# Residual and bias sums of tiles 0 to 5 formed inside PSUM and copied out by ScalarE, with new positions for the side work

### Which function is being tuned?

```python
def _L0_attn_ref(x, ...):                 # a Mamba block, then a small feed-forward block
    h = _mamba(x, ...)                    # projections, conv of 4 taps, silu, softplus, scan over 16 states,
                                          # gate by silu(z), out projection (512 -> 256)
    h = _ln(h + x, ln1_w, ln1_b)          # first sum of the change: residual
    f = jnp.einsum('bld,ed->ble', h, ffn_w1) + ffn_b1
    f = jnp.where(f >= 0, f, SLOPE * f)
    f = jnp.einsum('ble,de->bld', f, ffn_w2) + ffn_b2
    return _ln(f + h, ln2_w, ln2_b)       # second sum of the change: bias ffn_b2 (h is already added in PSUM)
...
xn = _layernorm(x, axis=-1)
x = x + _L0_attn_ref(xn, ...) + _L0_ffn_ref(xn, ...)   # the second: 8 gelu experts, the top 2 kept per token
```

### Which lines change?

For tiles 0 to 5 the residual is added by TensorE: after the out projection it transposes the 2 blocks of xnT of each tile into the same PSUM accumulation. For the same tiles the bias ffn_b2 is the first product of the second layer's accumulation, an identity matrix times the bias rows. VectorE's six sums of 128x512 (L1180, L1187) are taken out; six copies of ScalarE from PSUM to h1 stand in their place. Tiles 6 and 7 keep VectorE's sums. Every position in SLOT that is not fixed is given anew. GpSimd's accumulating DMA names its slice by the number of tiles, which is the same slice as before.

```diff
 SLOT = {
...
-    "pe_out": ((56.89292,), (141.5648, 115.01869)),
+    "pe_out": ((62.33025,), (111.89855, 42.81704)),
...
-    "pe_f2": ((84.58769, 69.90006), (177.36464, 152.48141, 180.36851, 162.23739)),
+    "pe_f2": ((85.23084, 47.95303), (174.45865, 161.96589, 179.14226, 175.06735)),
...
-    "dve_res1": ((74.58573,), (148.19505, 157.36583)),
-    "dve_stat1": ((5.53441, 3.7679), (113.06374, 100.15432, 112.38547)),
-    "dve_res2": ((92.09747,), (180.84252, 187.29356)),
-    "dve_stat2": ((54.35882, 75.87221), (166.27613, 133.95237, 130.14114)),
+    "dve_stat1": ((75.72599, 45.34682), (157.42749, 153.92118, 42.26962)),
+    "dve_stat2": ((95.05407, 64.31378), (182.56571, 189.50045, 186.86343)),
...
+    "act_res1": ((72.21761,), (146.11853, 154.43756)),
+    "act_res2": ((92.9058,), (175.87906, 199.36817)),
 }
...
             def project_out(j, bank, n):
                 for g in range(G):
                     t = pe.matmul(bank[:, n * DM:(n + 1) * DM], yT[:, g, j % J * P:(j % J + 1) * P],
-                                  wout_s[:, g, :], start=(g == 0), stop=(g == G - 1))
+                                  wout_s[:, g, :], start=(g == 0), stop=(j in TILES[LAST] and g == G - 1))
+                if j not in TILES[LAST]:
+                    for kk in range(K):
+                        t = pe.matmul(bank[:, n * DM + kk * P:n * DM + (kk + 1) * P], xnT[:, kk, j * P:(j + 1) * P], ident[:, :],
+                                      is_transpose=True, start=False, stop=(kk == K - 1))
                 return t
...
             def second_layer(j, bank, n):
 
                 r = slice(j % J * P, (j % J + 1) * P)
+                if j not in TILES[LAST]:
+                    pe.matmul(bank[:, n * DM:(n + 1) * DM], ident[:, :], fb2_s[:, :], start=True, stop=False)
                 for m in range(F):
-                    pe.matmul(bank[:, n * DM:(n + 1) * DM], fT[:, m, r], f2_s[:, m, :], start=(m == 0), stop=False)
+                    pe.matmul(bank[:, n * DM:(n + 1) * DM], fT[:, m, r], f2_s[:, m, :],
+                              start=(j in TILES[LAST] and m == 0), stop=False)
...
             def post():
                 for k in range(LAST):
-                    res_at, stat_at = row("dve_res1", k), row("dve_stat1", k)
-                    for p in pairs(k):
-                        yield next(res_at)
-                        w.wait_ge(s_omm, p + 1)
-                        w.wait_ge(s_wrc, 1)
-                        if p >= J // 2:
-                            w.wait_ge(s_out[p - J // 2], 16)
-                        w.wait_ge(s_xn, k + 1)
-                        dve.tensor_tensor(h1[:, duo(p), :], halves(side_ps, DM), xn[:, 2 * p:2 * p + 2, :], ALU.add).then_inc(s_res1, 1)
-                    yield from stats(2 * k, k, stat_at)
...
+                    yield from stats(2 * k, k, row("dve_stat1", k))
+                    yield from stats(2 * k + 1, k, row("dve_stat2", k))
                 yield from late()
...
+            def take_sums():
+                for k in range(LAST):
+                    for p, at in zip(pairs(k), SLOT["act_res1"][k]):
+                        yield at
+                        w.wait_ge(s_omm, p + 1)
+                        w.wait_ge(s_wrc, 1)
+                        if p >= J // 2:
+                            w.wait_ge(s_out[p - J // 2], 16)
+                        act.activation(h1[:, duo(p), :], halves(side_ps, DM), ACT.Copy).then_inc(s_res1, 1)
+                    for p, at in zip(pairs(k), SLOT["act_res2"][k]):
+                        yield at
+                        w.wait_ge(s_f2mm, p + 1)
+                        w.wait_ge(s_h1tr, turns_before(k + 1))
+                        w.wait_ge(s_hn, 2 * k + 1)
+                        act.activation(h1[:, duo(p), :], halves(side_ps, DM), ACT.Copy).then_inc(s_res2, 1)
+
```

More of the change, by code:

```diff
@@ L33 @@
 SLOT = {
[L34 to L40, removed]
@@ L41 @@
-    "pe_turn_y": ((69.6979, 71.34333), (140.22805, 142.05164, 144.1674, 151.62395)),
-    "pe_out": ((56.89292,), (141.5648, 115.01869)),
-    "pe_turn_h": ((77.2461,), (160.99693, 162.51456)),
-    "pe_f1": ((77.75039, 81.00744), (161.75415, 166.27237, 171.03334, 172.4865)),
-    "pe_f2": ((84.58769, 69.90006), (177.36464, 152.48141, 180.36851, 162.23739)),
-    "pe_cent": ((19.64197,),),
-    "pe_route": ((17.54143,), (103.69187,)),
-    "pe_m1": ((23.74829, 26.12612, 27.03352, 29.12357, 31.68666, 42.4598, 47.05678, 52.0647), (103.61316, 106.31711, 108.03205, 110.38834, 112.74196, 113.8335, 115.24158, 117.27324)),
@@ L49 @@
[L49 to L53, removed]
+    "pe_turn_x": ((2.83626, -60), (-36.18902,)),
+    "pe_in": ((4.35635, -27.79726, 11.02014, 13.84935), (64.73115, 73.4005)),
@@ new lines @@
+    "pe_x": ((21.72591, -39.91365, -40.31042, -39.83222), (82.02173, 69.28318, 76.6282, 48.44226)),
+    "pe_dt": ((27.57176, 28.64308, 31.56978, 33.49103), (83.81396, 85.32877)),
+    "pe_skip": ((44.22171, 47.61742, 49.15136, 51.35466), (87.76992, 101.20083)),
+    "pe_turn_c": ((59.98653,), (103.93492,)),
+    "pe_z": ((0.18761, 3.29798, 4.96307, 9.79433, 14.26859, 12.72126, 66.94474, 68.83933),),
+    "pe_turn_y": ((69.88854, 71.48635), (140.54238, 142.23808, 147.23005, 150.52259)),
+    "pe_out": ((62.33025,), (111.89855, 42.81704)),
@@ new lines @@
+    "pe_turn_h": ((76.84257,), (160.54624, 162.62295)),
+    "pe_f1": ((77.75408, 80.26529), (153.09633, 167.53209, 170.3359, 172.1028)),
+    "pe_f2": ((85.23084, 47.95303), (174.45865, 161.96589, 179.14226, 175.06735)),
+    "pe_cent": ((18.08702,),),
+    "pe_route": ((-30.05468,), (103.5181,)),
+    "pe_m1": ((22.72411, 26.68114, 28.15386, 29.10957, 32.91721, 42.22075, 47.99425, 53.11285), (96.07032, 106.54833, 108.17451, 110.67488, 112.35155, 113.50934, 115.49639, 119.74539)),
+    "pe_gate": ((24.29163,), (125.82407,)),
@@ L54 @@
+    "pe_m2": ((74.1552, 77.59856, 30.68456, 61.9164, 89.12307, 89.48733, 91.31212, 86.69527), (182.89544, 181.88492, 185.83268, 188.44087, 193.11067, 195.71016, 201.51518, 229.38838)),
+    "act_turn_x": ((0.63629, -32.77873), (61.20211,)),
+    "act_in": ((3.93421, 4.49015, 10.09969, -21.70346), (67.06374, 74.5696)),
+    "act_begin": ((-8.86539, -35.86901, -19.32529, -54.73989),),
     "act_silu": ((12.45,), (75.96,)),
-    "act_skip": ((11.44695, -8.80408, 20.19731, 12.13726), (79.39052, 40.75269, 82.1511, 23.19801)),
@@ L56 @@
-    "act_keep": ((-4.09258,), (60.12555,)),
-    "act_dt": ((26.11208, 32.23373, 32.88078, 34.00857), (85.88054, 88.7766)),
+    "act_skip": ((2.92323, 10.4649, 22.35133, 21.84767), (78.97088, 17.26249, 81.50429, 2.77824)),
+    "act_keep": ((-44.47936,), (16.6329,)),
+    "act_dt": ((27.01546, 30.98523, 32.96232, 34.00857), (86.9569, 88.38929)),
     "act_soft": ((34.01,), (88.9,)),
-    "act_yin": ((42.05793, 46.31919, 48.06714, 52.84445), (96.16859, 97.37484)),
-    "act_z": ((-1.85252, 1.62424, 6.74566, 8.74, 12.10884, 31.44599, 65.70104, 68.05139),),
@@ L61 @@
[L61 to L67, removed]
@@ L68 @@
-    "act_gate": ((54.16514,), (124.09895,)),
-    "act_gelu": ((56.01,), (124.5,)),
[L70 to L73, removed]
-    "dve_res1": ((74.58573,), (148.19505, 157.36583)),
@@ L106 @@
-    "pool_fill": ((-48.24294, -17.45808, -42.18066, -53.82092, -5.914, -48.78795, -33.10313),),
-    "pool_rows": ((-7.67658, -5.34561),),
-    "dve_sum_up": ((4.39235, 9.49318, 13.11709, 8.90148, 14.49646, -5.88258, 17.24464, 19.25164, -6.31517, 21.26265, 25.02306, 22.37907, 35.47412, -0.41773, 39.47622, 25.34071, 38.96264, 33.24655, 26.89872, 43.8264, 15.11566, 26.43643, 51.82224, 36.57539, 57.83945, 33.58943, 59.59746, 64.24339, 39.89719, 24.28625, 33.86875, 68.5685), (70.9685, 37.896, 75.92074, 60.33121, 80.73172, 51.91905, 84.21403, 68.73944, 90.09979, 90.47255, 95.90593, 46.29038, 97.46312, 94.74014, 99.64634, 65.09407, 103.69237, 103.09544, 107.89322, 97.83728, 111.85983, 65.95915, 116.91243, 114.29998, 119.9969, 86.20377, 123.18758, 83.07644, 125.52353, 120.62828, 135.65573, 94.25436), (137.21118, 123.7999, 139.54193, 134.98066, 142.14548, 136.84987, 149.81673, 140.78155, 153.75631, 144.26511, 157.49315, 158.36324, 158.88638, 160.85805, 162.79647, 158.51145, 167.65817, 161.10552, 172.80519, 158.58664, 155.9314, 178.86221, 148.34159, 185.41015, 103.86196, 190.55943, 153.50591, 156.82468, 146.44354, 196.5465, 162.57624, 199.07536)),
+    "act_yin": ((41.84816, 46.16316, 29.81974, 52.81654), (96.34632, 102.01173)),
@@ new lines @@
+    "act_z": ((-3.59407, 0.73449, 6.07309, 8.91751, 11.17224, 32.83652, 66.97933, 67.38325),),
+    "act_yT": ((68.65888, 65.97394), (138.98042, 90.1262, 146.28833, 132.04258)),
+    "act_norm1": ((75.05086,), (156.99106, 19.98487)),
+    "act_h": ((53.71137,), (158.49072, 159.9103)),
+    "act_f1": ((77.84337, 82.92438), (162.03205, 165.36313, 169.41784, 159.6686)),
+    "act_norm2": ((104.07683,), (222.21333, 130.38879)),
+    "act_gex": ((12.7114,), (113.34351,)),
```

(82 more changed lines are left out.)

### What did one profiled run look like?

The page is one execution under the profiler, slowest core; times in us unless marked ns, Lnnn a source line. Parts: engine busy times, 40 slices in busy tenths (PEclk is TensorE's granted clock), DMA queues, the critical chain, the costliest instruction groups (busy, mean ns, idle before and its releaser), DMA issues.

```text
span 328.2 us, 3953 instructions; the slowest of 8 cores (320.2 to 328.2 us)
## 1 busy us (share of the span) xinstructions
PE 272.5 (83%) x1214; PEld 190.5 (58%) x1214; DVE 279.5 (85%) x435; ACT 220.5 (67%) x415; POOL 226.1 (69%) x172
## 2 busy tenths in 40 slices
PE   1899978999683979999998999965469769999994
PEld 0654435345353658877886645544357554788893
DVE  2589998599989899968998898998998999999524
ACT  3468869688979767897967777769835466542140
POOL 3236700775796999887869988988579778676101
PEclk9999997799897888888888888866568869999999
DMA  6916781032004353465366386546463245310100
GB/s 152 280 37 63 232 246 65 11 59 37 33 0 98 102 120 68 98 136 120 61 134 116 75 162 130 98 99 119 92 91 52 44 69 106 103 33 2 64 3 32
DMA packets 16646, 29.90 MB, mean 91 GB/s; under 512 B 1656, under 2 KB 9152, under 8 KB 16368
## 3 DMA queue, kind: packets, MB, share of 16 engines
q1 hardware_dynamic: 14320, 21.25, 29.4%
q0 software_dynamic: 2304, 8.39, 13.2%
HBM read 20.03 MB, written 1.21 MB: 65 GB/s over the span
## 4 chain that ended last, share of the span: by engine, by line
PE 46%; DVE 24%; issue 12%; ACT 10%; DMA 4%; POOL 3%; SPq 0%; POOLq 0%; DVEq 0%; ACTq 0%
DVE hrows L1031 13%; PE hT L698 11%; PE moe_ps L1010 8%; PE moe_ps L989 5%; DVE y L1044 5%; PE side_ps L858 4%; PE side_ps L880 3%; PE pre_ps L721 3%; DMA win_s<-in_win 2%; ACT dA L1308 2%; DMA y<-moving 2%; PE side_ps L872 2%; POOL bu L1593 2%; PE pre_ps L716 2%; PE moe_ps L979 1%
## 5 line engine op out<-in xcount | busy, mean ns | idle before, releaser
L1593 POOL TENSOR_TENSOR bu<-xs,bbc 128x1024 f32<-128x1024 f32 x62 | 151.4, 2485 | 19.4 <-DVE hrows L1031 17.8
L1031 DVE TENSOR_TENSOR_SCAN hrows<-dA,carry,bu 128x512 f32<-128x512 f32 (+1 forms) x119 | 112.9, 996 | 2.2 <-ACT dA L1308 2.1
L698 PE MATMUL hT<-small_s,hrows 128*128 128x128 f32 x512 | 88.0, 315 | 29.0 <-DVE y L1044 13.9
L1308 ACT ACTIVATE dA<-dt,small_s 128x256 f32<-128x256 f32 (+1 forms) x173 | 89.9, 543 | 32.2 <-DVE hrows L1031 31.8
L698 PEld LDWEIGHTS hT<-small_s,hrows 128*128 128x128 f32 x512 | 68.5, 160 | 60.8 <-DVE hrows L1031 20.3
L1044 DVE SCALAR_TENSOR_TENSOR y<-hT,cT,y 128x512 f32<-128x512 f32 x96 | 68.3, 738 | 15.7 <-PE hT L698 14.7
L989 PE MATMUL moe_ps<-xnT,m_s 128*128 128x512 f32 x64 | 35.7, 687 | 0.9 <-ACT hid L1564 0.6
L1031 DVE TENSOR_TENSOR_SCAN hrows<-dA,bu 128x256 f32<-128x256 f32 x54 | 33.3, 671 | 1.1 <-ACT dA L1308 1.0
L1010 PE MATMUL moe_ps<-m_s,hid 128*128 128x256 f32 x128 | 32.6, 408 | 0.0
L1010 PEld LDWEIGHTS moe_ps<-m_s,hid 128*128 128x128 f32 x128 | 26.1, 206 | 4.0
L1472 ACT ACTIVATE moving<-hT,cT 128x512 f32<-128x512 f32 x32 | 20.9, 681 | 4.9 <-PE hT L698 4.7
(11 more groups left out here) (202 smaller groups left out, 393.7 us busy)
## 6 DMA issues: line engine op xcount, KB each, us to landing
y<-moving POOLq DMA_DIRECT2D x16, 512.0 KB, 5.1
bbc<-bc_rows SPq DMA_DIRECT2D x16, 256.0 KB, 3.9
grow<-g_rows SPq DMA_DIRECT2D x16, 256.0 KB, 4.1
bbc<-bc_rows SPq DMA_DIRECT2D x30, 128.0 KB, 4.7
m_s<-in_m SPq DMA_DIRECT2D x2, 1024.0 KB, 12.0
win_s<-in_win SPq DMA_DIRECT2D x2, 512.0 KB, 9.1
f_s<-in_f SPq DMA_DIRECT2D x2, 512.0 KB, 6.8
xres<-in_x SPq DMA_DIRECT2D x1, 1024.0 KB, 14.1
```

The costliest lines, as they stand in the source:

```text
L698: t = pe.transpose(hT[i % NHT][:, g * P:(g + 1) * P], hrows[:, (q * G + g) % (GROUPS * G), at:at + P], ident[:, :])
L1031: dve.tensor_tensor_scan(hrows[:, s % (GROUPS * G), 0:W[k]], dA_tile(s), bu_tile(i)[:, r, :], carry[:, n, g:g + 1] if k else 0.0, ALU.mult ...
L1308: act.activation(dA_tile(s), dt[:, g, held(k)], ACT.Exp, scale=nega[:, g, n:n + 1]).then_inc(s_dA, 1)
L1593: pool.tensor_tensor(bu_tile(i), xs[:, blk, held(k)], b_row(q).unsqueeze(1).to_broadcast([P, n, W[k]]), ALU.mult).then_inc(s_bu, 1)
```

### How fast was the old version?

| Quantity | Before |
| --- | --- |
| time, median of 3 runs (lowest to highest) | 338.27 us (332.89 to 340.22) |
| the profiled execution: own time, span of its slowest core | 329.96 us, 328.2 us |
| busy in that span: PE, DVE, POOL, ACT | 272.5, 279.5, 226.1, 220.5 us |
| the chain that ended last, by engine: PE, DVE, issue, ACT | 46%, 24%, 12%, 10% |
| spans of the cores, lowest to highest | 320.2 to 328.2 us |
| granted clock, median of die 0 and of die 1 | 0.922, 0.862 |

### Did it help?

The kernel now needs 1.1% more time.

| Quantity | Before | After |
| --- | --- | --- |
| time, median (lowest to highest) | 335.58 us (331.25 to 340.22), 4 runs | 335.61 us (334.92 to 336.53), 4 runs |
| ratio to before, 95% interval | | 1.0114 [1.0064, 1.0164] |
| profiled execution: own time, span of its slowest core | 329.96 us, 328.2 us | 336.18 us, 334.4 us |
| busy in that span: PE, DVE, POOL, ACT | 272.5, 279.5, 226.1, 220.5 us | 268.1, 282.0, 225.8, 222.6 us |
| the chain that ended last | PE 46%, DVE 24%, issue 12% | PE 23%, DVE 22%, POOL 17%, issue 16% |

The change made the kernel about 1.1% slower. The two medians are alike and the ratio is not 1 because some executions before ran with one die at a lower clock, and the ratio leaves such executions out. VectorE was relieved of six sums, yet its busy time went up, from 279.5 to 282.0 us.

The account below looks back on a forecast made before the run. No single engine was taken to bound the kernel: VectorE is busiest, but the chain that ended last lies mostly on TensorE. The terms summed to about zero, 0.7 us was added, and the forecast was 339 us, range 331 to 345.

Parts of the forecast that it names:

- within 2%: Outcome for the whole kernel's time: within 2% of before, chance 0.66; faster by over 2% had 0.18, slower 0.16.
- the sum of the prediction: Whole kernel: -1.4 + 1.2 + 1.8 - 1.3, about zero, and 0.7 us added for TensorE being full before 200 us.
- VectorE's relief: Six sums off VectorE, 4.1 us; 1.4 us comes back from 200 to 270 us, 1.3 us is shed after.
- the middle stretch: From 200 to 270 us, middle piece ends its scan and begins projection out: VectorE busy 66.80 of 70 us, TensorE 50.60.
- ScalarE's 3.5 us of copies: Six copies of 128x512 on ScalarE at 0.584 us, each about 0.1 us shorter than the sum it replaces.
- TensorE's extra work: Twelve more transposes, 3.4 us, and six more products of 256 columns, 2.7 us: 6.1 us in all.
- 1.2 us and 1.8 us: About half of eight transposes' 2.3 us, unhidden from 200 to 270 us; four bias products, 1.8 us, after 270 us.
- The new positions can move this by several us either way, and the rows do not say which.: All reassigned positions: could shift the forecast time several us in either direction, direction unknown.
- full TensorE: From 130 to 200 us TensorE is busy 66.55 of 70 us, for which 0.7 us was added.

### Why was the prediction right in outcome and where its steps failed?

The forecast was 339 us in a range of 331 to 345, with "within 2%" as the likeliest. The measured median was 335.61 us, and the ratio to the kernel before 1.0114 [1.0064, 1.0164]. So the likeliest outcome and the range held, in part by luck: the sum of the prediction came to +0.7 us on a base of 338.27 us, the change cost 3.8 us by the ratio, and the median of the kernel before was 335.58 us once a fourth execution was in. Several steps under the sum failed.

**Main cause of the measured loss.** A VectorE scan that reads both its operands from SBUF stood still while GpSimd worked without a pause: the new positions put a product of 128x512 between two of 128x1024 at about 225 us, and the longest scan grew from 3.1 to 6.7 us. With GpSimd's order there (that product and two DMA issues) put back to that of the kernel before, and all else as in the change, the scan fell to about 3.0 us and the kernel took 332.32 us, against 332.67 us for the kernel before on the same chip (329.59 to 334.50): the loss was gone within the scatter. Its cores took 326.4 us where the change's took 329.4, at a granted clock of 0.92 and more; at like clocks the gain was 1.6 to 2.2 us. In the kernel before, the same product moved to the new place made the scan 1.4 us and the kernel 1.8 us longer (ratio 1.0055 [1.0023, 1.0088]). With the one product put back alone, two products still ran on, the scan took 5.5 us, and the kernel gained nothing (335.57 us).

**VectorE's relief, "what I expect to come back".** The prediction took 1.4 us back in the middle stretch and 1.3 us behind it. The sums did go (4.0 us), but two small operations, a comparison of 128x32 and a scaling of 8x256, were now held behind GpSimd and took 4.9 us in place of 0.7, and VectorE waited 4.3 us for exponentials (core 0 of the change) in place of 1.1 (core 1 before). So nothing of the relief is left in VectorE's own time. What the held small operations cost the kernel was not tried. A step that failed was to give ScalarE's 3.5 us of copies no term and no reason for it. With the operations of the change, copies placed by hand and nearly the positions of before, the kernel took 339.93 us against 331.16, and its cores 4 to 7 us more at the same clock, with none of the three operations held longer than before: VectorE waited 3.2 us for a copy and 2.1 us more for exponentials, while ScalarE, which works in program order, sat idle for 4.4 us at copies whose input from TensorE was not ready. In the change itself the copies stand better and VectorE waited 0.2 us for them. That the copies cause its longer waits for exponentials is argued, not shown.

**TensorE's extra work.** Twelve transposes at 0.284 us were right (3.4 us; the trace after has twelve at 0.297, 3.6 us). The bias was counted as six products at 0.444 us, 2.7 us; the trace has twelve records for six tiles, at 0.396 us, so 4.8 us. A float32 product of this kernel shows as two records: four products for each of six tiles stood as x48 in the profile of before. The prediction then charged 1.2 us and 1.8 us of it to the path. With all of it left out and the rest of the change kept, the cores took 328.9 us against 329.4 at a clock of 0.92 and more, and 331.0 against 332.0 at 0.90 to 0.92. So its count was too low and its price on the path too high.

**"The new positions can move this by several us either way, and the rows do not say which."** The sum gave them no term, and they were the main cause. A look at the table could have warned: it puts the product h<-h,ln_s (129.8) and a DMA issue (125.7) next to GpSimd's products, at the time of VectorE's scans with both operands in SBUF, and in the kernel before one such scan already took 3.1 us in place of 0.7.

**The clock.** The prediction gave it no term. At the same clock the change is 7 to 8 us slower (329.4 against 322.1 us at 0.92 and more, 332.0 against 324.1 at 0.90 to 0.92), not the 3.8 us that 1.1% comes to. But none of its 32 cores was below 0.90, and 96 of the 168 cores before were at 0.84 to 0.87, at 327.8 us. In the profiled execution before, core 6 held 0.81, between half and full speed, from 120 to 210 us, as all of cores 4 to 7 did for 123 to 137 us, while core 1 was at full speed from 130 to 210. The prediction's "full TensorE" before 200 us was read on that core 6, busy 66.55 of 70 us; on core 1 TensorE was busy 61.28. No core of the profiled execution after shows 0.81. Why the change stays clear of it is open: less work for TensorE does not do it, since without the transposes and bias products five of six runs had cores at 0.77 to 0.89. Also open is what the kernel with GpSimd's order put back still loses at equal clock, 4 to 6 us (326.4 against 322.1 at 0.92 and more, 327.9 against 321.9 below 0.93). The two small operations are still held there (4.9 us), and VectorE waits 4.6 us for exponentials; neither was tested.

### What carries over to other kernels?

Work moved to an engine with idle time is cheap only if what it waits for is ready when its turn comes. Where an engine works in program order and feeds a fuller one, price the wait that the new work puts in front of the feed, not only its busy time. When VectorE's busy time does not fall by what was taken away, look for the same operation with a much longer mean: here three groups took 7.8 us more, against 4.0 us taken away. Where VectorE reads two operands from SBUF, place GpSimd's long operations so that it pauses between them. And before two profiles are compared, sort the cores by granted clock, and see that the mean clock within a class is the same.

### What did the runs show of the hardware?

- A VectorE scan of 128x256 with both operands in SBUF takes 0.7 us when GpSimd is still, 3.1 us across one GpSimd product of 128x1024, 4.5 us across one and one of 128x512, 5.5 us across two, and 6.7 us across two and one of 128x512. The scan was let in when GpSimd paused, not between two of its operations. Two scans of 128x512 that read dA in PSUM took 2.45 us beside the same products.
- An operation of 8x256 took 2.0 us in place of 0.32, and a comparison of 128x32 up to 2.7 us in place of 0.2. Small size does not protect. Unlike the scan, both were let in at the end of one GpSimd operation, while the next one ran.
- A held operation counts as busy in the profile, and no idle time or releaser is shown for it.
- Besides half speed (0.50, 1.2 GHz) and full speed (1.00, 2.4 GHz), the granted clock stood at 0.81 for stretches, from about 110 us on. In one execution of the kernel with the copies at hand-chosen positions, cores 0 and 1 had it and cores 2 and 3 of the same die did not. From 120 to 180 us core 0 at 0.81 did 272 matmuls in 57.7 us of busy time, and core 2 at 1.00 did 302 in 52.4 us.
- In twelve runs of one kernel (before, with the one product moved) the cores' mean clocks ranged from 0.77 to 0.93; the medians of their spans were 342.6 us below 0.80 (4 cores) and 321.1 us at 0.92 and more (16).
